# The last pair of heads taken batch by batch, with the next stage's first steps drawn into its drain

### Which function is being tuned?

```python
attn = einsum('bnqk,bknd->bqnd', p, v).reshape(b, s, NH * VD)
hid = hidden_states + einsum('bsd,hd->bsh', attn, o_w)
x2 = rmsnorm(hid, ln2_w).reshape(-1, h)
probs = softmax(x2 @ gate_w.T)
top_w, top_i = top_k(probs, 4)
...
sgu = x2 @ sh_gu_w.T
sg, su = (sgu[..., :SHI], sgu[..., SHI:])
shared = (silu(sg) * su) @ sh_down_w.T
return hid + (routed + shared).reshape(b, s, h)
```

### What does the change do?

The last pair leaves the common slot code and gets its own. Its units are taken in the order of UNITS: both heads of batches 0 and 1, then both heads of batches 2 and 3. The projections of its second head and the output projection of the pair before are spread over the slots accordingly. The pair's own output projection for the first two token groups moves into slots 5 and 6, and the squares of those tokens into slots 6 and 7 of ScalarE. Behind the pair, the first half of the tokens gets its norm, its transposes, logits and first gate-up pass ahead of the second half's. The order of the shared expert's passes against the prefix sum and the lists changes, seven and six zero matmuls become eight, and some banks are assigned anew.

```diff
 LANES = 8
 PAD = 128
 TAIL_WARM = 36
-HEAD_WARM = (7, 6)
+HEAD_WARM = 8
 MASKED = -1.0e30
 
 C_LOWB, C_ROW, C_SLOT, C_NUM, C_LOW, C_THR, C_VAL, C_DST, CONSTS = 0, 128, 256, 304, 352, 608, 616, 648, 696
@@ -167,7 +167,7 @@
...
-        n4 = Norm("n4", bank[4:8], ("stat", "var", "h", "tr", "hT", "hh", "hl"))
+        n4 = Norm("n4", bank[0:2] + bank[6:8], ("stat", "var", "h", "tr", "hT", "hh", "hl"))
...
+        LAST = PAIRS - 1
+        N_LAST = 8 * LAST
+        F_LAST = BEFORE + PER_PAIR * LAST
+        UNITS = ((0, 0), (0, 1), (1, 0), (1, 1), (0, 2), (0, 3), (1, 2), (1, 3))
+        FILL_LAST = {0: ((0, Q_, 0), (1, K_, 0)), 3: ((2, Q_, 1),), 4: ((3, K_, 1),)}
+        FREED = {0: -1, 2: 0, 4: 1, 6: 2}
+
+        def pe_values_last(pe, u):
+            a, b = UNITS[u]
+            if u == 0:
+                pe.wait_ge(s_fe3, 2 * F_LAST)
+            if u in FREED:
+                pe.wait_ge(s_ol3, 4 * LAST + FREED[u])
+            pe_values3(pe, N_LAST + u, b, O_PS[a], a)
+
+        def pe_bank_last(pe, i, kind, part):
+            if i == 0:
+                pe.wait_ge(s_w3l, 2 * LAST + 2)
+            elif i >= 2:
+                pe.wait_ge(s_acc, 4 * LAST - 3 + i)
+            pe_bank3(pe, F_LAST + i, F_PS[i % 2], 1, kind, part)
+
+        def pe_last3(pe):
+            for u in range(8):
+                if u == 1:
+                    pe.wait_ge(s_fe3, 2 * (F_LAST + 2))
+                elif u == 5:
+                    pe.wait_ge(s_fe3, 2 * (F_LAST + 4))
+                if u < 7:
+                    pe_scores3(pe, N_LAST + u + 1, (u + 1) % 2, *UNITS[u + 1], False)
+                for i, kind, part in FILL_LAST.get(u, ()):
+                    pe_bank_last(pe, i, kind, part)
+                if u < 2:
+                    pe_wo3(pe, LAST - 1, F_LAST + 2, range(u, u + 1), outputs=3)
+                elif u == 2:
+                    pe_wo3(pe, LAST - 1, None, range(2, 4))
+                elif u in (5, 6):
+                    pe_wo3(pe, LAST, F_LAST + 4, range(u - 5, u - 4), outputs=2)
+                if u == 0:
+                    pe_pv3(pe, N_LAST - 1, LAST - 1, 1, 3, 2 * LAST - 1, False)
+                else:
+                    pe_values_last(pe, u - 1)
+                pe_transpose3(pe, N_LAST + u, u % 2, False)
+            pe_values_last(pe, 7)
...
+        def act_out_last(act, j):
+            i, a = divmod(j, 2)
+            act.wait_ge(u3.o, N_LAST + 2 * (j + 1))
+            act.wait_ge(s_wd3, 4 * LAST - 2 + 2 * i)
+            act.activation(o3h[:, a, i * 512:(i + 1) * 512], O_PS[a][:, :], ACT.Copy).then_inc(s_oe3, 1)
+
+        def dve_out_last(dve, j):
+            i, a = divmod(j, 2)
+            dve.wait_ge(s_oe3, 4 * LAST + j + 1)
+            cols = slice(i * 512, (i + 1) * 512)
+            dve.tensor_tensor(o3l[:, a, cols], O_PS[a][:, :], o3h[:, a, cols].bitcast(F32), ALU.subtract)\
+               .then_inc(s_ol3, 1)
+
+        def act_bank_last(act, i, kind, part):
+            act_bank3(act, F_LAST + i, F_PS[i % 2], 1, kind, part)
+
+        def dve_bank_last(dve, i, kind, part):
+            dve_bank3(dve, F_LAST + i, F_PS[i % 2], 1, kind, part)
+
+        def act_squares(act, tiles):
+            rms_scalar(act, n4, acc, tiles, s_acc, lambda t: 4 * LAST + t // 2 + 1)
...
+        def act_last3(act):
+            for u in range(8):
+                act_pt3(act, N_LAST + u - 1, (u + 1) % 2, False)
+                fills = FILL_LAST.get(u, ())
+                for fill in fills[:1]:
+                    act_bank_last(act, *fill)
+                if u < 7:
+                    act_exp(act, u3, N_LAST + u + 1, (u + 1) % 2, False)
+                for fill in fills[1:]:
+                    act_bank_last(act, *fill)
+                if u == 0:
+                    act_o3(act, 2 * LAST - 1, 1, 1)
+                elif u in (2, 4, 6):
+                    act_out_last(act, u // 2 - 1)
+                if 2 <= u < 2 + SC:
+                    act_shared_high(act, u - 2)
+                if u == 3:
+                    act_wo3(act, LAST, False)
+                elif u == 5:
+                    act_expert_high(act, 0)
+                elif u >= 6:
+                    act_squares(act, range(2 * u - 12, 2 * u - 10))
+            act_pt3(act, N_LAST + 7, 1, False)
+            act_out_last(act, 3)
...
+        def dve_last3(dve):
+            for u in range(8):
+                dve_pt3(dve, N_LAST + u - 1, (u + 1) % 2)
+                if u < 7:
+                    dve_max(dve, u3, N_LAST + u + 1, (u + 1) % 2)
+                fills = FILL_LAST.get(u, ())
+                for fill in fills[:1]:
+                    dve_bank_last(dve, *fill)
+                if u == 2:
+                    dve_wo3(dve, LAST - 1, range(2, 3))
+                if u < 7:
+                    dve_recip(dve, u3, N_LAST + u + 1, (u + 1) % 2)
+                for fill in fills[1:]:
+                    dve_bank_last(dve, *fill)
+                if u < 2:
+                    dve_wo3(dve, LAST - 1, range(u, u + 1))
+                elif u == 2:
+                    dve_wo3(dve, LAST - 1, range(3, 4))
+                elif u in (5, 6):
+                    dve_wo3(dve, LAST, range(u - 5, u - 4))
+                if u == 0:
+                    dve_o3(dve, 2 * LAST - 1, 1, 1)
+                elif u in (2, 4, 6):
+                    dve_out_last(dve, u // 2 - 1)
+                if u == 1:
                     dve.wait_ge(s_lb, DONE + 32)
                     dve.tensor_copy(lowb[:, :], cst[:, C_LOWB:C_LOWB + P]).then_inc(s_lb, 1)
                     dve.memset(onesb[:, :], 1.0).then_inc(s_lb, 1)
-            return slot
-
-        def pool_slot3(pool):
-            def slot(p, a, b, u, first, last, end):
-                if last and (a, b) == (1, 2):
-                    pool_wo3(pool, p)
-                if not end:
-                    pool_normalise(pool, u3, 8 * p + u + 1, (u + 1) % 2)
-                if u in (2, 5) and not last:
-                    pool_w3(pool, 2 * p + int(u == 5) + 2, int(u == 5))
-                if (a, b) == (0, 3) and not last:
-                    pool_wv3(pool, p + 1)
-                if (a, b) == (1, 3) and not last:
-                    pool_wo3(pool, p)
-                if last and 2 <= u < 2 + SC:
+            dve_pt3(dve, N_LAST + 7, 1)
...
+        def pool_last3(pool):
+            for u in range(8):
+                if u < 7:
+                    pool_normalise(pool, u3, N_LAST + u + 1, (u + 1) % 2)
+                if u == 3:
+                    pool_wo3(pool, LAST)
+                if 2 <= u < 2 + SC:
                     pool_shared_low(pool, u - 2)
...
-        LG_PS, PF_PS, LS_PS = (bank[1], bank[3]), bank[4], bank[5]
+        LG_PS, PF_PS, LS_PS = (bank[3], bank[5]), bank[4], bank[5]
...
         def pool_moe(pool):
+            rms_gpsimd(pool, n4, 0)
             pool_index(pool)
-            for g in range(2):
-                rms_gpsimd(pool, n4, g)
+            rms_gpsimd(pool, n4, 1)
             pool.wait_ge(s_xd, DONE + STORED)
...
         def act_moe(act):
-            for g in range(2):
-                act_hT4(act, g)
-            for g in range(2):
-                hT_scalar(act, n4, g, high=True)
+            act_hT4(act, 0)
+            hT_scalar(act, n4, 0, high=True)
+            act_squares(act, range(GT, NT))
+            act_hT4(act, 1)
+            hT_scalar(act, n4, 1, high=True)
...
-            if v == 1:
-                pe.wait_ge(s_rt, 4)
+            if v == 1 and halves[-1]:
+                pe.wait_ge(s_rt, 2)
...
         def pe_moe(pe):
+            pe.wait_ge(u3.ex, 2 * 4 * H3)
+            transposes(pe, n4, h, 0)
+            pe_wo3(pe, LAST, None, range(2, 4))
             pe.wait_ge(s_gate, 16)
-            for g in range(2):
-                pe_zeros(pe, HEAD_WARM[g], bank[0])
-                transposes(pe, n4, h, g)
-            for g in range(2):
-                pe_logits(pe, g)
+            pe.wait_ge(s_pl3, 2 * 4 * H3)
+            pe_logits(pe, 0)
             pe_gate_up(pe, 0)
+            transposes(pe, n4, h, 1)
             pe_gate_up(pe, 1, (0,))
+            pe_logits(pe, 1)
+            pe_gate_up(pe, 1, (1,))
+            pe_zeros(pe, HEAD_WARM, bank[4])
             pe_prefix(pe)
-            pe_gate_up(pe, 1, (1,))
+            pe_gate_up(pe, 2)
             pe_down(pe, 0)
-            pe_gate_up(pe, 2)
+            pe_gate_up(pe, 3)
             for k in range(TOPK):
                 pe_list(pe, k)
             pe_down(pe, 1)
-            pe_gate_up(pe, 3)
+            pe_gate_up(pe, 4)
             pe_down(pe, 2)
-            pe_gate_up(pe, 4)
+            pe_gate_up(pe, 5)
             pe_down(pe, 3)
-            pe_gate_up(pe, 5)
             pe_turn(pe, 0)
...
         def dve_moe(dve):
-            hT_vector(dve, n4, 0)
+            dve_apply4(dve, 0)
+            dve_out_last(dve, 3)
+            dve_residual(dve, 0)
+            dve_residual(dve, 1)
+            dve_wo3(dve, LAST, range(2, 3))
```

(113 more changed lines are left out.)

### Where does the old version spend its time?

How to read it: one execution, slowest core, us unless ns; L and a number is a source line. 1 busy time by engine, 2 the same in 40 slices (tenths; PEclk the granted TensorE clock), 3 DMA queues, 4 the chain that set the end, 5 groups by cost and what they waited for, 6 DMA issues and landing times.

```text
span 627.6 us, 13462 instructions
## 1 busy us (share of the span) xinstructions
PE 596.5 (95%) x4049; PEld 524.1 (84%) x4049; DVE 441.1 (70%) x1152; ACT 356.2 (57%) x1124; POOL 315.0 (50%) x400
## 2 busy tenths in 40 slices
PE   8788988999998999999999999999799999999997
PEld 4677766799877999999999999998678889999964
DVE  4686778888857777778777777777687786444424
ACT  2557888744357656576665756665554365554420
POOL 7888888300284433423424334444402778777750
PEclk9789999999999999999999999999998999999999
DMA  5998960050000110202010202004283452333428
GB/s 155 219 148 238 160 74 3 1 157 0 2 1 0 34 36 2 67 0 67 0 67 0 67 0 66 1 20 160 55 180 139 137 169 92 104 102 101 108 89 324
DMA packets 28129, 52.49 MB, mean 84 GB/s; under 512 B 4251, under 2 KB 16155, under 8 KB 27995
## 3 DMA queue, kind: packets, MB, share of 16 engines
q1 hardware_dynamic: 22515, 38.92, 23.9%
q0 software_dynamic: 4512, 12.33, 6.5%
q10 hardware_dynamic: 1056, 0.66, 0.7%
HBM read 39.31 MB, written 12.58 MB: 83 GB/s over the span
## 4 chain that ended last, share of the span: by engine, by line
PE 76%; DVE 6%; POOL 5%; DMA 5%; ACT 3%; issue 3%; SPq 1%; ACTq 0%; POOLq 0%; DVEq 0%
PE bank L235 48%; PE bank L1720 6%; PE bank L1143 3%; PE bank L1228 2%; PE bank L506 2%; PE bank L1135 2%; DMA hx<-yb 2%; PE bank L1647 2%; POOL p L627 2%; PE bank L1710 1%; PE bank L1691 1%; PE bank L489 1%; DMA x<-in 1%; DMA Gf<-in 1%; PE bank L522 1%
## 5 line engine op out<-in xcount | busy, mean ns | idle before, releaser
L280 POOL TENSOR_TENSOR p_sb<-p_sb,prec 128x256 f32<-128x256 f32 (+1 forms) x128 | 62.2, 506 | 161.0 <-DVE prec L274 161.0
L617 ACT ACTIVATE p<-bank,nmax 128x256 f32<-128x256 f32 (+1 forms) x128 | 52.5, 425 | 21.2 <-DVE nmax L609 20.6
L627 POOL TENSOR_TENSOR p<-p,rec 128x512 f32<-128x512 f32 x48 | 50.1, 1053 | 17.6 <-DVE rec L622 17.4
L1510 POOL DMA_INDIRECT yb<-acc,dst x47 | 48.3, 1028 | 15.6 <-issue 13.7
L235 PE MATMUL bank<-hTh,w3h 128*128 128x512 f32 x128 | 52.8, 412 | 0.0
L1937 DVE COPY hx<-bank 88x256 f32<-88x256 f32 x47 | 19.8, 420 | 46.3 <-PE bank L1710 46.2
L235 PE MATMUL bank<-hTh,w3l 128*128 128x512 f32 x128 | 50.5, 394 | 0.0
L235 PE MATMUL bank<-hTl,w3h 128*128 128x512 f32 x128 | 50.0, 391 | 0.0
L235 PE MATMUL bank<-G,xTh 128*128 x188 | 49.6, 346 | 0.0
L1720 PE MATMUL bank<-wd,hx 88*128 x188 | 48.3, 379 | 0.0
L267 ACT ACTIVATE p_sb<-bank,nmax 128x256 f32<-128x256 f32 x64 | 30.4, 475 | 29.2 <-DVE nmax L260 29.2
(11 more groups left out here) (267 smaller groups left out, 2067.9 us busy)
## 6 DMA issues: line engine op xcount, KB each, us to landing
Gf<-in SPq DMA_DIRECT2D x16, 352.0 KB, 5.1
qk<-staged SPq DMA_DIRECT2D x36, 128.0 KB, 6.2
staged<-qk SPq DMA_DIRECT2D x8, 512.0 KB, 8.1
w<-in SPq DMA_DIRECT2D x16, 256.0 KB, 3.6
wd<-in SPq DMA_DIRECT2D x1, 2816.0 KB
wv<-in SPq DMA_DIRECT2D x9, 256.0 KB, 3.8
wo<-in SPq DMA_DIRECT2D x9, 256.0 KB, 2.8
hx<-yb SPq DMA_DIRECT2D x2, 1024.0 KB, 10.3
```

Source lines behind the costliest of these rows:

```text
L280: pool.tensor_tensor(p, p, r.to_broadcast(p.shape), ALU.mult).then_inc(u.pn, 1)
L617: act.activation(job.probs(n % 2)[:, k, :], job.scores()[:, k, :], ACT.Exp, bias=nmax1[:, n % 2, i:i + 1], accum_out=sums1[:, n % 2, i:i + ...
L627: pool.tensor_tensor(p, p, rec1[:, n % 2, job.stats].unsqueeze(2).to_broadcast(p.shape), ALU.mult)\
L1510: pool.indirect_dma_start(yb[:, :], bass.IndirectOffsetOnAxis(ap=dst[:, s:s + 1], axis=0), ysb[:, s % OUTS, :], None)\
```

### How fast was the old version?

| what | value |
|---|---|
| time, median of 3 runs | 630.42 us (630.27 to 631.32) |
| the profiled execution's own time | 629.44 us |
| its span in the profile | 627.6 us |
| TensorE busy | 596.5 us, 95% |
| VectorE busy | 441.1 us, 70% |
| ScalarE busy | 356.2 us, 57% |
| GpSimd busy | 315.0 us, 50% |
| chain that ended last: on TensorE | 76% |
| granted TensorE clock, mean | 0.989 of full speed |

### Faster or slower?

New time over old: 1.0093, so slower.

| what | before | after |
|---|---|---|
| time, median | 630.35 us (10 runs, 628.62 to 631.32) | 636.22 us (9 runs, 633.82 to 637.29) |
| ratio to before | 1 | 1.0093, 95% interval 1.0079 to 1.0107 |
| profiled execution's own time | 629.44 us | 635.86 us |
| its span | 627.6 us | 634.0 us |
| chain that ended last: TensorE, GpSimd | 76%, 5% | 72%, 6% |

The kernel became 5.9 us slower. By the ratio's interval that is 5.0 to 6.7 us.

What follows compares the result with a forecast made beforehand. TensorE, with holes, bounds this stretch; closing all would save 5.7 us, but new holes eat that. Prefix sum 2.3 us later, 1.5 us less behind it: routed slots about 0.8 us later, so 631.1 us, range 628.0 to 633.6.

Steps and rivals of the forecast that it cites:

- The step that failed: End of the sum, behind the lists: routed slots start about 0.8 us later than before, and the rest is unchanged.
- Holes in the drain: Last pair's slots: TensorE idle about 4 us in slots 6 and 7, 2 to 2.5 us in the slots before.
- The first gate-up pass: Behind the last pair: the first gate-up pass should start about 3.5 us earlier than its 463.5 us.
- The prefix sum: Behind the second half's logits and VectorE's mask: starts near 470 us instead of 467.7, 2.3 us later.
- The start of the routed slots: Behind the prefix sum: half a pass, 1.5 us, less is left, so the slots start about 0.8 us later.
- The way to the other side: Last pair: squares fit ScalarE's free time, holes close to about 2 us, second logits end before 463.5 us; about 627.0 us.

### Why was the prediction wrong?

The forecast was 631.1 us, 628.0 to 633.6, with 0.36 for slower by over 0.2%; the kernel took 636.22 us against 630.35 before, 5.9 us slower, ratio 1.0093 (1.0079 to 1.0107).

**The main cause.** The token lists were ready about 5 us later, and with them GpSimd's train of 47 gathers and 47 scatters, which runs at about 1.28 us a transfer without a gap and whose last gather already landed only 0.2 us before TensorE used it. After the change the first gather went out at 486.32 us instead of 481.34, and TensorE, 3.8 us behind through most of the slots, fell to 6.4 us behind at the last gathers. Starting the train alone 5.3 us later in the kernel before, with TensorE's slots 0.05 us later at the first and 0.7 us in the middle, took 634.95 us against 629.64: 5.3 us slower. Putting the lists back to their old place in the kernel after gave 633.17 us, though its slots started 0.7 us later still.

The train is the later of two limits, not the only one. In the profiled executions 3.8 of the 6.4 us at the last slot are TensorE's own, there before any slot waits for a gather, and 2.6 us come from such waits. With the lists put back no slot waited for a gather, and 3.5 us of loss were left. With the lists put back and the two long waits of the last pair filled with zeros the kernel took 631.82 us against 629.85. No run splits these last 2.0 us. On TensorE a gate-up pass behind the lists took 4.41 us there, at a granted clock of 0.50, where other passes took 2.76.

**The step that failed.** The sum ended with "the routed slots start about 0.8 us later than before. The rest is unchanged." It followed only TensorE. By the prediction's own numbers the lists had to end some 3.8 us later: 2.3 us for the start of the prefix sum and 1.5 us because the stretch between prefix sum and lists grew from one and a half passes with a down product to two passes with one. The lists feed GpSimd, not TensorE's next pass, so this lateness is not made good by less work behind them. GpSimd's issue times were in the trace, 0.30 us of "issue" ahead of each transfer, and were not laid beside TensorE's need. With the lists moved behind one more gate-up pass and nothing else changed, the kernel before took 632.78 us, 3.1 us slower, while its slots started 0.2 us later and the train 2.4 us: over half of the change's loss from this order alone.

**Why the busy share did not show it.** Between 560 and 600 us GpSimd is busy for 30.55 of 40 us, 76%, in both kernels, and the missing quarter is the 0.30 us of issue ahead of every transfer: in none of the eight traces did two of its transfers start less than 1.24 us apart. The Trainium skill, page Perfetto Trace Analysis, section Identifying Performance Opportunities, says that for GpSimd the occupancy is a fair measure of how near it is to its limit. Here the measurement says otherwise.

**Holes in the drain: right in size, the named cause only a small part.** The prediction had 2 to 2.5 us idle in the pair's earlier slots and about 4 in the last two, with one pair of squares queued on ScalarE ahead of the turned probabilities. Measured: 0.71, 0.75 and 0.44 us, then 3.21 and 1.13, 6.2 us in all. ScalarE's timeline of after shows the queue:

```profile
446.53 0.60 ACT L1358 ACTIVATE ctxTh<-bank 128x512 fp32r<-128x512 f32 x1
447.01 0.42 ACT L187 ACTIVATE sq<-acc 128x256 f32<-128x256 f32 x1
447.32 0.21 ACT L187 ACTIVATION_READ_ACCUMULATOR sq<-acc 128x1 f32 x1
447.62 0.42 ACT L187 ACTIVATE sq<-acc 128x256 f32<-128x256 f32 x1
447.94 0.19 ACT L187 ACTIVATION_READ_ACCUMULATOR sq<-acc 128x1 f32 x1
448.03 0.36 ACT L1150 ACTIVATE pt3h<-bank 128x256 fp32r<-128x256 f32 x1
```

VectorE waited only 0.41 us for that last row, since it had its own additions until 448.0 us. So the squares are a small part of the 3.21 us; that the rest is the softmax's round through the engines is argued; no run shows it.

**The first gate-up pass: right.** Forecast 3.5 us earlier, measured 3.1 (460.23 against 463.30 us).

**The prefix sum: right in kind, too small.** Forecast 2.3 us later, measured 3.3 (471.0 against 467.7 us). About 0.6 us of the miss is the forecast's own adding up: its first gate-up pass at 460.0 us, one and a half passes (4.14), the second half's transposes (1.0), its logits (1.8) and VectorE's 3.7 us give 470.6 us, where it wrote "near 470". Measured, the second logits ended at 467.6 us, 0.7 us later than these terms give, and VectorE's stretch behind them took 3.3 us instead of 3.7. The clock was not in the sum at all: TensorE was idle for 3.21 and 1.13 us, the granted clock then stood at 0.50 (1.2 GHz of 2.4) from 452 to 456 us, and the output projection's 24 matmuls took 4.08 us there. With zeros in both waits they took 3.01 us, and the prefix sum came 1.1 us earlier, counted from the pair's sixth slot (27.3 against 28.4 us). Without this cost the other terms would have come out at about the 2.3 us forecast, in part by luck. The Trainium skill, page TensorE: Matmul & The Clock Gate, section What's actually happening, says that the throttled clock is the default and that activity releases it; the trace agrees, with 1.00 in the kernel with zeros and 0.50 in the one without.

**The start of the routed slots: wrong size.** Forecast 0.8 us later, measured 3.4. On TensorE this is the term that was too small. Beside the 1.0 us of the prefix sum, the first gate-up pass behind it took 2.98 us where others took 2.76, the down product behind the lists 3.35 instead of 2.79 (granted clock 0.60 and 0.54 in the four microseconds from 484 us, 0.50 and 0.82 in those from 479 us before), and the fifth down product waited 0.34 us for VectorE's shared product and took 1.99 us instead of 1.73. VectorE came to it late: between the third down product, which releases VectorE's residual sums, slot numbers and first expert's low part (4.9 us, from 492.66 to 497.57), and the fifth, which needs the shared product behind them, TensorE now has one gate-up pass where it had two.

**The way to the other side** needed the drain's holes to close to about 2 us. They came to 6.2 us (in the kernel before, 4.3 us).

### What carries over to other kernels?

Before a stage is reordered, ask of each result who waits for it, and follow each of these engines to the end, not only the busiest. Beyond its slack, a train without gaps on a second engine turns a late start into as much lateness at the end (here 5.3 us into 5.3 us), however little of the span it seems to be busy; its slack is read at its last member (here 3.8 us from issue to use against 3.6 us to land), not at its first. And work that is moved into a drain need not fill its holes: the last pair's waits came to 6.2 us where they had been 4.3.

### What did the runs show of the hardware?

**One wait of 3.2 us and one of 1.1 us behind it halved TensorE's clock for about seven microseconds.** In the kernel before the longest wait in this stretch was 1.79 us and the clock stayed at 1.00, as it did in the kernel after with zeros in both waits. In the kernel after the clock fell not in the long wait but behind it: 1.00 in 448 to 450 us, 0.57 in 450 to 452, 0.50 until 456, 0.72 in 456 to 458.

**A VectorE instruction was held up beside a GpSimd one.** Filling the waits brought TensorE's last values forward, and with them GpSimd's widening of the row numbers, which waits for them. It then ran beside VectorE's scaling of the first four tiles. Timeline of the kernel after with zeros in both waits and the lists put back to their old place:

```profile
451.45 2.44 DVE L1889 SCALAR_TENSOR_TENSOR h<-acc,rstd,wb 128x256 f32<-128x256 f32 x4
...
452.50 1.11 POOL L1620 CAST xg<-cst 128x1024 bf16<-128x1024 f32 x1 [1.59 <-PE bank L1227]
```

In the kernel after the cast began at 452.98 us, at the end of the scaling (451.34 to 453.00 us), and the four took 1.66 us. Here one of the four took 1257 ns where the others took 476, and the transposes waited 0.85 us for it. The kernel with zeros alone shows the same, 2.44 us for the four and 1258 ns for the longest. The Trainium skill, page SBUF — State Buffer, section Who interferes with whom, says that a VectorE instruction with two SBUF inputs contends with a GpSimd instruction that reads SBUF, and that the order of issue decides which of the two blocks. The trace agrees: the cast ran from 452.50 to 453.61 us, and the last scaling, which began at 452.6, ended at 453.89.

**A gather late in the kernel once landed late.** When the unchanged kernel after ran again, its gather for the 45th slot took 5.3 us from issue (593.87 us) to use (599.22), with 3.00 us of it idle on TensorE, where the first profile had 3.7; that execution took 638.19 us. The times of this kernel lay further apart in that series (633.61 to 638.19 us in 4 runs) than with zeros in the waits and the lists put back, where no slot waits for a gather (630.50 to 633.47 us in 10 runs); that such landings are the cause is not shown. The Trainium skill, page Perfetto Trace Analysis, section DMA Instruction — SWDGE (GPSIMD), says that the profiler's end of such a transfer is when its descriptors are made, not when its data has moved; the trace agrees, with 0.98 us for most of these instructions in the kernel after and 2.7 to 7.1 us from their issue to landing.
